# Phases of 64 channels and four states instead of 128 channels and two, in a Mamba-style scan

**Profiler page.** The page is one execution under the profiler, slowest core; times in us unless marked ns, Lnnn a source line. Parts: engine busy times, 40 slices in busy tenths (PEclk is TensorE's granted clock), DMA queues, the critical chain, the costliest instruction groups (busy, mean ns, idle before and its releaser), DMA issues.

```text
span 1161.6 us, 24616 instructions
## 1 busy us (share of the span) xinstructions
PE 1045.8 (90%) x9544; PEld 580.5 (50%) x9544; DVE 912.9 (79%) x970; ACT 799.5 (69%) x1542; POOL 924.9 (80%) x779
## 2 busy tenths in 40 slices
PE   2469879999999999999999999999999999999973
PEld 2245435555555455555555455455555455455532
DVE  5549889887888888887888888887888878877822
ACT  0376567578776788578876788578776788578623
POOL 3439988886997979887997979887997979899930
PEclk8679979998999999999999999999999989999986
DMA  5331312102030201202030201212030301211000
GB/s 144 104 113 20 96 36 67 46 33 78 3 121 1 96 16 51 71 32 80 3 120 1 99 13 56 65 39 73 3 120 2 107 5 56 66 50 61 2 10 11
DMA packets 33133, 63.04 MB, mean 54 GB/s; under 512 B 6477, under 2 KB 15290, under 8 KB 33018
## 3 DMA queue, kind: packets, MB, share of 16 engines
q1 hardware_dynamic: 31738, 59.89, 15.7%
q0 software_dynamic: 1280, 1.58, 0.9%
HBM read 58.71 MB, written 2.75 MB: 53 GB/s over the span
## 4 chain that ended last, share of the span: by engine, by line
PE 56%; POOL 14%; ACT 10%; issue 9%; DVE 8%; DMA 1%; SPq 0%; ACTq 0%; DVEq 0%; POOLq 0%
PE ps L905 18%; PE ps L891 18%; POOL hring L505 10%; DVE hring L1100 4%; PE ps L821 3%; PE ps L786 3%; PE ps L833 2%; PE ps L801 2%; PE ps L857 2%; PE ps L791 2%; ACT decay L692 2%; PE ps L765 2%; PE ps L796 2%; DVE diagB L1056 2%; DVE xc L1079 1%
## 5 line engine op out<-in xcount | busy, mean ns | idle before, releaser
L1100 DVE TENSOR_TENSOR_SCAN hring<-decay,ps 128x768 f32<-128x768 f32 x384 | 659.3, 1743 | 110.7 <-PE ps L891 109.9
L505 POOL TENSOR_TENSOR hring<-hring,crep 128x768 f32<-128x768 f32 x384 | 690.0, 1819 | 68.3 <-DVE hring L1100 65.2
L692 ACT ACTIVATE decay<-dt,a_neg 128x382 f32<-128x382 f32 x768 | 416.3, 605 | 16.9 <-DVE hring L1100 16.6
L891 PEld LDWEIGHTS ps<-diagB,dtuT 64*128 64x128 f32 x4608 | 298.9, 191 | 179.7 <-issue 91.8
L891 PE MATMUL ps<-diagB,dtuT 64*128 64x128 f32 x4608 | 373.3, 294 | 17.0 <-DVE hring L1100 15.7
L905 PE MATMUL ps<-hring,ident 64*64 64x384 f32 x3072 | 339.8, 513 | 6.6 <-ACT yhalf L705 3.8
L905 PEld LDWEIGHTS ps<-hring,ident 64*64 64x64 f32 x3072 | 83.1, 133 | 62.1 <-issue 9.3
L574 ACT ACTIVATE dt<-ps,chan 128x384 f32<-128x384 f32 x48 | 27.8, 579 | 76.0 <-PE ps L801 75.7
L705 ACT ACTIVATE yhalf<-ps 128x384 f32<-128x384 f32 x96 | 41.7, 486 | 54.6 <-PE ps L905 54.4
L476 POOL TENSOR_TENSOR log_e<-log_e,lost 128x384 f32<-128x384 f32 x48 | 48.1, 1001 | 33.0 <-DVE lost L1090 33.0
L801 PE MATMUL ps<-xdbl,w_dt 44*128 44x384 f32 x96 | 45.9, 561 | 16.4 <-DVE xc L1079 12.9
(11 more groups left out here) (138 smaller groups left out, 1015.5 us busy)
## 6 DMA issues: line engine op xcount, KB each, us to landing
crep<-c_rows SPq DMA_DIRECT2D x128, 384.0 KB, 3.5
decay<-in_x_pad SPq DMA_DIRECT2D x2, 768.0 KB, 8.7
crep<-in_patches SPq DMA_DIRECT2D x1, 1536.0 KB, 10.6
out<-hh SPq DMA_DIRECT2D x16, 96.0 KB, 2.7
c_rows<-xdbl SPq DMA_DIRECT2D x64, 6.0 KB
out<-hh SPq DMA_DIRECT2D x16, 48.0 KB, 2.9
w_in<-in_w_in SPq DMA_DIRECT2D x1, 576.0 KB, 4.1
w_fc<-in_w_fc SPq DMA_DIRECT2D x2, 288.0 KB
```

What stands on the lines that cost most here:

```text
L505: g.tensor_tensor(h, h, crep[:, i, :], ALU.mult).then_inc(S["prodd"], 1)
L692: ins = a(dst[:, :, n, 0:L - 1], src, ACT.Exp, scale=a_neg[:, dr, c, 2 * i + n:2 * i + n + 1])
L891: ins = mm(bank[:, :, p, :], dtuT[rows, (UNITS * k + u) % 2, p, :], diagB[rows, dr, p, 2 * i * SPAN:(2 * i + 2) * SPAN], start=True, stop= ...
L1100: v.tensor_tensor_scan(hring[:, Q % HRING, :][:, way], decay[:, Q % DECAYS, dr:dr + PHASE][:, way], filled[:, way], 0.0, ALU.mult, ALU.add ...
```

**Timings so far.**

| what | value |
|---|---|
| median of 3 runs | 1167.6 us (1166.45 to 1167.64) |
| profiled execution, own time | 1163.35 us |
| its span | 1161.6 us |
| TensorE (PE) busy | 1045.8 us, 90% |
| GpSimd (POOL) busy | 924.9 us, 80% |
| VectorE (DVE) busy | 912.9 us, 79% |
| ScalarE (ACT) busy | 799.5 us, 69% |

**Reference program.**

```python
dA = jnp.exp(jnp.einsum('bld,dn->bldn', dt, A))
dBu = jnp.einsum('bld,bln->bldn', dt * u, Bm)
h = dA_t * h + dBu_t                      # per token t
y = jnp.einsum('bdn,bn->bd', h, C_t)      # then + u * Dskip
```

**Change tried.** A phase now handles 64 channels and four states. The two states' rows lie in one 64-row tile: partitions 0 to 31 and 32 to 63 hold two pairs of states of 32 channels, partitions 64 to 127 the same of 32 others. `fill` makes 24 matmuls of 64 rows by 32 columns instead of 6 of 64 by 128, on eight tiles of the array. `reduce` runs once for two phases: eight matmuls with a 64x32 stationary matrix (`half`) add the two states' rows. The decays need dt in the new arrangement: eight DMAs per unit copy it from `dt` to `dt_rep` (`spread`). The C buffer has half the rows and is loaded in four pieces of 32 partitions. The scan ring has eight buffers instead of six, `dt` two instead of three, the image patches of the last two blocks are loaded into the ring instead of the C buffer, the weights of A are reordered on the host, the first fill comes earlier in TensorE's order, one ScalarE table load is written out, and the timetable has new phase numbers.

```diff
-DECAYS, HRING = 6, 6
+DECAYS, HRING = 6, 8
...
-    "W4": ((19,), 20), "U3": ((20,), 21), "H2": ((21, 22), (23, 24)), "D5": ((24,), 25), "U4": ((27,), 28),
-    "W5": ((28,), 29), "XP": ((30, 31, 32), 33), "D0": ((33,), 34), "W0": ((37,), 38), "U5": ((38,), 38),
-    "Y0": ((39,), 40), "D1": ((40,), 41), "U0": ((41,), 42), "W1": ((45,), 46), "Y1": ((47,), 47),
+    "W4": ((19,), 19), "U3": ((19,), 20), "H2": ((20, 21), (22, 23)), "D5": ((24,), 25), "U4": ((27,), 29),
+    "W5": ((29,), 30), "XP": ((30, 31, 32), 33), "D0": ((34,), 35), "U5": ((35,), 36), "W0": ((37,), 38),
+    "Y0": ((39,), 40), "D1": ((41,), 41), "U0": ((42,), 45), "W1": ((46,), 47), "Y1": ((47,), 47),
...
-        a_neg = sb("a_neg", [128, 2, CH, STATE])
+        a_neg = sb("a_neg", [128, 2, CH, 2, PAIRS])
...
-        dt = sb("dt", [128, 3, COLS])
+        dt = sb("dt", [128, 2, COLS])
+
+        dt_rep = sb("dt_rep", [128, 2, 2, COLS])
...
-        crep = sb("crep", [128, PAIRS, PHASE])
+        crep = sb("crep", [128, FOURS, PHASE])
...
-            return k, u, u // CH, u % CH, i
+            return k, u, u // CH, u % CH, i // 2, i % 2
+
+        def spread_done(U):
+
+            return (("dt_even", "dt_odd")[U % 2], 128 * (U // 2 + 1))
+
+        def summed(Q):
+
+            return ("reduced", (Q + 1) // 2)
...
-            def send_c(kk, dr):
+            def send_c(kk, dr, i):
 
                 m = 2 * kk + dr
                 sp.wait_ge(S["c_written"], 128 * (kk + 1))
-                for i in range(PAIRS):
-
-                    at_least(sp, "prodd", 3 * PAIRS * (m - 1) + 2 * PAIRS + i + 1)
-                    sp.dma_start(crep[:, i, :], bass.AP(cdram.tensor, (m * PAIRS + i) * PHASE,
-                                                        [[0, 128], [1, PHASE]])).then_inc(S[f"c_loaded_{i}"], 16)
+
+                at_least(sp, "prodd", 3 * PAIRS * (m - 1) + 2 * PAIRS + 2 * i + 2)
+                for part in range(4):
+                    sp.dma_start(crep[part * 32:part * 32 + 32, i, :],
+                                 bass.AP(cdram.tensor, (m * PAIRS + 2 * i + part % 2) * PHASE, [[0, 32], [1, PHASE]]))\
+                        .then_inc(S[f"c_loaded_{i}"], 16)
+
+            def spread(k, j):
+
+                U = UNITS * k + j
+                sp.wait_ge(S["dt_ready"], U + 1)
+
+                at_least(sp, "decay_ready", PAIRS * (U - 1))
+                for h in range(2):
+                    for part in range(4):
+                        src = 64 * (part // 2) + 32 * h
+                        sp.dma_start(dt_rep[part * 32:part * 32 + 32, U % 2, h, :], dt[src:src + 32, U % 2, :])\
+                            .then_inc(S[spread_done(U)[0]], 16)
...
-            send_c(0, 0)
+            spread(0, 0)
+            for i in range(FOURS):
+                send_c(0, 0, i)
+            spread(0, 1)
             for k in range(BLOCKS):
-                send_c(k, 1)
+                spread(k, 2)
+                spread(k, 3)
+                send_c(k, 1, 0)
+                send_c(k, 1, 1)
+                send_c(k, 1, 2)
+                spread(k, 4)
+                send_c(k, 1, 3)
+                spread(k, 5)
                 if k < BLOCKS - 1:
                     write_c(k + 1)
-                    send_c(k + 1, 0)
+                    spread(k + 1, 0)
+                    send_c(k + 1, 0, 0)
+                    send_c(k + 1, 0, 1)
+                    spread(k + 1, 1)
+                    send_c(k + 1, 0, 2)
+                    send_c(k + 1, 0, 3)
...
             def product(Q):
-                k, u, dr, c, i = where(Q)
-                if c == 0:
-                    at_least(pool, f"c_loaded_{i}", 16 * (2 * k + dr + 1))
+                k, u, dr, c, i, h = where(Q)
+                if c == 0 and h == 0:
+                    at_least(pool, f"c_loaded_{i}", 64 * (2 * k + dr + 1))
                 at_least(pool, "scanned", Q + 1)
-                h = hring[:, Q % HRING, :]
-                g.tensor_tensor(h, h, crep[:, i, :], ALU.mult).then_inc(S["prodd"], 1)
+                x = hring[:, Q % HRING, :]
+                g.tensor_tensor(x, x, crep[:, i, :], ALU.mult).then_inc(S["prodd"], 1)
...
-                    at_least(act, "dtu_ready", U - 2)
+
+                    at_least(act, *spread_done(U - 2))
                     at_least(act, *full((U - 2) // UNITS, f"U{(U - 2) % UNITS}"))
-                    a(dt[:, U % 3, :], pre_bank, ACT.Relu, bias=chan[:, 1, c:c + 1])
+                    a(dt[:, U % 2, :], pre_bank, ACT.Relu, bias=chan[:, 1, c:c + 1])
...
+                nc.scalar.preload_act_table_set("silu_and_others")
...
             def decays(Q):
 
-                k, u, dr, c, i = where(Q)
+                k, u, dr, c, i, h = where(Q)
                 at_least(act, "scanned", Q - DECAYS + 1)
                 U = UNITS * k + u
-                at_least(act, "dt_ready", U + 1)
+                at_least(act, *spread_done(U))
                 lo = 0 if dr else 1
-                src = dt[:, U % 3, :].rearrange("p (b l) -> p b l", b=PER)[:, :, lo:lo + L - 1]
+                src = dt_rep[:, U % 2, h, :].rearrange("p (b l) -> p b l", b=PER)[:, :, lo:lo + L - 1]
                 dst = decay[:, Q % DECAYS, 1:1 + PHASE].rearrange("p (b n l) -> p b n l", b=PER, n=2)
                 for n in range(2):
-                    ins = a(dst[:, :, n, 0:L - 1], src, ACT.Exp, scale=a_neg[:, dr, c, 2 * i + n:2 * i + n + 1])
+                    ins = a(dst[:, :, n, 0:L - 1], src, ACT.Exp, scale=a_neg[:, dr, c, h, 2 * i + n:2 * i + n + 1])
                 ins.then_inc(S["decay_ready"], 1)
...
             def fill(Q):
 
-                k, u, dr, c, i = where(Q)
+                k, u, dr, c, i, h = where(Q)
                 at_least(pe, "scanned", Q - 1)
-                if i == 0:
+                if i == 0 and h == 0:
                     at_least(pe, *free(k, f"U{u}"))
                     at_least(pe, *free(k, "BTB" if dr else "BTF"))
                 for p in range(PARTS):
-                    for s in range(PER):
-                        rows = slice(s * SPAN, (s + 1) * SPAN)
-                        at = 0 if s else 512 - 2 * L
-                        bank = ps[:, Q % 2 * 2 + s, at:at + 2 * L].rearrange("p (n j t) -> p n j t", n=2, t=SPAN)
-                        ins = mm(bank[:, :, p, :], dtuT[rows, (UNITS * k + u) % 2, p, :],
-                                 diagB[rows, dr, p, 2 * i * SPAN:(2 * i + 2) * SPAN], start=True, stop=True,
-                                 tile_position=(s * SPAN, 0))
+                    for part in range(4):
+                        for s in range(PER):
+                            rows, to = slice(s * SPAN, (s + 1) * SPAN), slice(part * 32, part * 32 + 32)
+                            group, pair = divmod(part, 2)
+                            col, state = 64 * group + 32 * h, 4 * i + 2 * pair
+                            at = 0 if s else 512 - 2 * L
+                            bank = ps[to, Q % 2 * 2 + s, at:at + 2 * L].rearrange("p (n j t) -> p n j t", n=2, t=SPAN)
+                            ins = mm(bank[:, :, p, :], dtuT[rows, (UNITS * k + u) % 2, p, col:col + 32],
+                                     diagB[rows, dr, p, state * SPAN:(state + 2) * SPAN], start=True, stop=True,
+                                     tile_position=(s * SPAN, part * 32))
                 ins.then_inc(S["filled"], 1)
 
             def reduce(Q):
 
 
-                k, u, dr, c, i = where(Q)
-
-                def four(lhs, rhs, start, stop):
-                    for odd in range(2):
-                        for h in range(2):
-                            rows = slice(h * 64, h * 64 + 64)
-                            ins = mm(ps[odd * 64:odd * 64 + 64, 4 + h, 0:COLS], lhs[rows, rows], rhs(odd)[rows],
-                                     start=start, stop=stop, tile_position=(h * 64, odd * 64))
-                    return ins
+                k, u, dr, c, i, _ = where(Q)
 
                 if i == 0:
                     at_least(pe, "y_taken", UNITS * k + u)
                     if dr == 0:
                         at_least(pe, "silu_done", 2 * k + 2)
-                        four(diag_skip[:, c, :], lambda d: xc[:, k % 2, d, c, :], True, False)
-                at_least(pe, "prodd", Q + 1)
-                v = hring[:, Q % HRING, :].rearrange("p (b n l) -> p n b l", b=PER, n=2)
-                four(ident, lambda odd: v[:, odd, :, :], dr == 1 and i == 0, i == PAIRS - 1)\
-                    .then_inc(S["reduced"], 1)
+                        for part in range(4):
+                            h, d = divmod(part, 2)
+                            for group in range(2):
+                                rows, col = slice(group * 64, group * 64 + 64), group * 64 + h * 32
+                                mm(ps[part * 32:part * 32 + 32, 4 + group, 0:COLS], diag_skip[rows, c, col:col + 32],
+                                   xc[rows, k % 2, d, c, :], start=True, stop=False, tile_position=(group * 64, part * 32))
```

(109 more changed lines are left out.)

2 lines of the change are left out of this document (1 added, 1 removed), and 6 rows, old and new, of the table POST.

**Forecast.** TensorE, busy 136.01 of 140 us, was taken as the bound, with GpSimd next: about 90 us saved over roughly 1,060 us of steady part, less a few microseconds, giving 1,085 us, range 1,050 to 1,200 us.

**Outcome.** Change in run time: -3.9%.

| | before | after |
|---|---|---|
| median | 1167.0 us (1166.4 to 1167.6, 4 runs) | 1120.5 us (1117.4 to 1126.5, 4 runs) |
| ratio | | 0.9608, 95% interval 0.9566 to 0.9649 |
| span of the profiled execution | 1161.6 us | 1119.6 us |

The kernel is 46.6 us faster. The first scan starts at 79.6 us before and at 81.0 us after, the last one at 1105.0 and 1061.9 us, so the difference lies between first and last scan: 1025.4 us before, 980.9 us after.

The account below looks back on a forecast made before the run.

Parts of the forecast that it names:

- the sums go from 0.81 us in each phase to 0.81 us in two: TensorE's sums: one set on eight tiles serves two phases in about 0.81 us, so 0.40 us per phase goes.
- TensorE sheds 75 to 150 us: TensorE sheds 0.2 to 0.4 us of about 2.7 us per phase, 384 times, falling to or below GpSimd.
- a fill of forty-eight small records takes 0.9 to 1.1 us instead of 0.87: TensorE's fills: four times as many loads of a quarter of the columns, estimated at 0.9 to 1.1 us.
- The rival that the prediction named: Small fill records need some 31 ns each: fill 1.5 us, phase 0.23 us longer, kernel near 1,255 us; slower overall 0.27.
- GpSimd, at 94% busy, sets the pace next, 128 us for 140: Steady part: GpSimd's unchanged work shrinks a 140 us stretch by 12 us, about 90 us over roughly 1,060 us.
- copies, ring and timetable count for nothing: Copies of dt land some phases ahead of use, ring and sums get slack; nothing is counted for them.
- takes a few microseconds off for waits that a new timetable leaves: Whole kernel: the gain is reduced by a few microseconds for waits left by the new timetable.

**Why the prediction was right, and where it was wrong.**

The forecast was 1,085 us with a range of 1,050 to 1,200 us and faster at 0.70. The time is 1120.5 us (ratio 0.9608, interval 0.9566 to 0.9649). The direction and the range held. The gain is 46.6 us where about 82 us were forecast, and the reason given for it was not the one, so that the time fell inside the range is in part luck.

The main cause, outright: the gain has two parts of some 21 and 25 us, of which the prediction counted neither. The new timetable, put alone into the kernel before (with a ScalarE table load written out and the matrices of B made in three steps instead of two), brought 1163.2 to 1142.4 us. With ring, C buffer, copies and sums on narrow tiles in each phase added, but wide fills of 64x128 tiles, the kernel took 1138.1 us, which is not clear of the 1142.4 us. With narrow fills of 64x32 tiles beside those sums it took 1112.6 us. The paired sums, the part that the prediction built on, then brought nothing: without them the kernel took 1112.6 us (ratio 0.9552, interval 0.9525 to 0.9578), with them 1120.7 us (0.9652, interval 0.9604 to 0.9700). Each part was measured in one place of this ladder only; in another order it may be worth something else.

- **That the sums go from 0.81 us in each phase to 0.81 us in two.** Right as a piece of TensorE work: 339.8 us became 182.9 us, and a paired set takes 0.83 us to the start of a matmul of another shape. Eight tiles do run side by side.
- **That so TensorE sheds 75 to 150 us, and that this becomes time.** The first half held, just above its upper end: TensorE's busy time fell by 152.8 us, from 1045.8 to 893.0 us. The second half failed for the sums. What they saved turned into waiting, and with the waiting came a lower clock. With the sums in each phase TensorE was busy 94% of the steady part at a granted clock of 1.00; paired, 86% at 0.95. The time at 1.2 GHz between first and last scan rose from 36.2 to 125.5 us. In these lines of the changed kernel TensorE is busy only 8.35 us of the 11 from 489 to 500 us and then works without a gap at 0.51 of full speed:

```profile
core 0: us, PE busy (x) PEld busy (x) DVE busy (x) ACT busy (x) POOL busy (x), PEclk, DMA share, GB/s
...
489.00:500.00 11.00, 8.35 (x272) 4.76 (x264) 10.23 (x19) 8.99 (x19) 9.35 (x8) 1.00 0.05 12
500.00:507.00 7.00, 7.00 (x82) 3.00 (x72) 4.16 (x4) 2.88 (x6) 7.00 (x6) 0.51 0.23 65
507.00:514.00 7.00, 5.99 (x147) 3.25 (x131) 5.71 (x4) 5.65 (x14) 5.46 (x4) 1.00 0.26 77
```

  The same four matmul records take 2.93 us in the second of these stretches and 1.56 us in the third:

```profile
503.21 2.93 PE L908 MATMUL ps<-pT,w_fc 96*128 96x384 f32 x4
...
507.23 1.56 PE L908 MATMUL ps<-pT,w_fc 96*128 96x384 f32 x4
```

  VectorE, busy 10.23 of 11 us in the first stretch, is busy only 4.16 of 7 us in the second, as the fills come late. The loss can be placed: in the six middle blocks (a block is 48 phases) the 37 phases with low clock took 112.5 us where the same phases took 86.6 us with the sums unpaired, and the other 251 took 627.4 us where they took 646.9 us. So the pairing won 19.5 us at full clock and lost 25.9 us beside the low clock. How much of this loss is the clock and how much the waits next to it is not shown, as no run held the clock up alone: idle matmuls put into nine gaps of a block cut the time at 1.2 GHz to 84.7 us and left the kernel at 1116.9 us, twice as many made it 1132.8 us. That the clock fell after a stretch with gaps agrees with the Trainium skill, "TensorE: Matmul & The Clock Gate", section "What's actually happening", by which a monitor sets the clock by how busy the engine has been recently.
- **That a fill of forty-eight small records takes 0.9 to 1.1 us instead of 0.87.** Wrong in size and in sign. It takes 0.68 us when the sums follow (0.68 to 0.73 us when they are unpaired) and 0.87 us when another shape does. The prediction priced the loads and missed that the 0.87 us of before also held a change of tile shape, 0.19 us in each phase, which fills and sums of one shape avoid. 0.19 x 384 is 73 us of TensorE; it gave 25.5 us of time. The Trainium skill, "TensorEngine Tiling (Array Packing)", section "Key Properties", has a change of tiling mode drain the engine; the trace agrees, with 0.19 us behind the narrow fills and 0.11 us behind matmuls on 64x64 tiles (0.81 against 0.70 us). The rival that the prediction named, small matmuls that can't be issued fast enough, did not come: forty-eight records pass in 0.68 us, one in 14 ns.
- **That GpSimd, at 94% busy, sets the pace next, 128 us for 140.** Half right. The way from first to last scan shrank from 1025.4 to 980.9 us, which makes 134 us for 140. GpSimd reached 91%, and halving its product took the kernel from 1120.5 to 1073.8 us, so it has the largest part in the pace. But it isn't alone: its share of the chain is only 27%, and VectorE waited 67.4 us for fills while TensorE waited for scans, as two fill slots tie them together. The waits of the changed kernel in the steady part (total us, times, longest):

```profile
PEld ps L945 <- DVE hring L1163: 98.1, 97, 3.5
DVE hring L1163 <- PE ps L945: 67.4, 69, 3.7
...
POOL hring L554 <- DVE hring L1163: 45.9, 54, 2.2
PE ps L945 <- DVE hring L1163: 44.1, 48, 3.2
```

- **That copies, ring and timetable count for nothing, and that one takes a few microseconds off for waits that a new timetable leaves.** The copies and the ring held as far as is known: ScalarE waited 18.7 us for the copies in all, and ring, C buffer, copies and the shape of the sums together moved the kernel by 4 us or nothing (1142.4 to 1138.1 us); no run took them out one by one. The timetable was wrong in sign: alone it gave 21 us. TensorE was busy 97% of the steady part before, which hides what was to be won by order alone. Once in a block it waited 1.75 us for the convolution on VectorE and then its clock was at 1.2 GHz for 3.4 to 6.8 us. With the new order this is gone: TensorE is busy 98% at a clock of 1.00, and a block lasts about 127 us instead of 130 to 132 us. Half of the 3.4 to 6.8 us is an estimate of the most that the clock can have cost; the rest is the waiting.

**What to carry to other kernels.**

Before a saving on a busy TensorE is counted as time, ask what it does in the time set free: here it waited in bursts, its clock went down, and the next burst of work took longer. Look for changes of tile shape between neighbouring matmuls and give neighbours one shape; the sign is that the same matmuls take longer up to the next start when another shape follows. And undo the parts of a large change one at a time: here the part with the largest saving on paper (145 us of TensorE) was worth less than nothing, and the timetable was worth 21 us.

**What the runs showed of the hardware.**

A change of tile shape behind a group of matmuls on 64x32 tiles costs 0.19 us at full clock (0.87 against 0.68 us for the same 48 records); behind eight records on 64x64 tiles it costs 0.11 us (0.81 against 0.70 us). Forty-eight matmul records on 64x32 tiles with 128 columns pass in 0.68 us. Less work can mean more time: 145 us less of TensorE in the sums (328.0 to 182.9 us) went with a rise of its time at 1.2 GHz from 36.2 to 125.5 us, and the kernel was 8 us slower.
